# A recommender tower's sums over d as three fp32r matmuls over split operands

### Which function is being tuned?

```python
def _cin_layer(X0, Xi, W, b):                     # W: (H, F0 * Fi)
    Wr = W.reshape(H, F0, Fi)
    return jnp.einsum('hjk,bjd,bkd->bhd', Wr, X0, Xi) + b[None, :, None]

e = jnp.stack([tbl_f[ids[:, f]] for f in range(39)], axis=1)   # (1024, 39, 16) float32
Xi = X0 = e
res = []
for W, b in ((W0, b0), (W1, b1), (W2, b2)):       # H = 128 in each layer
    Xi = _cin_layer(X0, Xi, W, b)
    res.append(Xi.sum(axis=2))                    # the sum over d
h = jnp.concatenate([jnp.concatenate(res, axis=1), dense_ctx], axis=1)
h = jnp.maximum(h @ W_top1 + b_top1, 0.0)         # 400 -> 512
h = jnp.maximum(h @ W_top2 + b_top2, 0.0)         # 512 -> 256
return h @ W_top3                                 # (1024, 1)
```

### What was edited?

The operands of the sum over d are split into a high part, as fp32r, and a low part, the rest, as fp32r. ScalarE copies x2 of each tile to `x2_hi`, and the four diagonal tiles of a chunk at once to `diag_hi`; GpSimd subtracts these from the originals for `x2_lo` and `diag_lo`. The sum becomes three fp32r matmuls into the same place: high by high, high by low, low by high. `x0_diag` shrinks from eight tiles to four and comes free with GpSimd's subtraction, `x2` shrinks from four buffers to two, and the sums of tiles 4 and 5 move to slots 67 and 75.

```diff
+SPLIT_AT = (34, 57, 96, 136)
+X2_RING = 4
+X2_HI_AT, X2_LO_AT = 8, 9
-Y_AT = [42, 46, 50, 55] + [BANKS * (s + 2) + 4 for s in range(4, TILES)]
+Y_AT = [42, 46, 50, 55] + [67, 75] + [BANKS * (s + 2) + 4 for s in range(6, TILES)]
...
# SyncE, diagonal(k, c)
-                if not (once(chunk) and chunk < 2):
-                    sp.wait_ge(y_done, TPC * (chunk - 1))
+                if not (once(chunk) and chunk < 1):
+                    sp.wait_ge(diag_lo_set, chunk)
...
# GpSimd
+            def diag_low(k, c):
+                chunk = CHUNKS * k + c
+                gp.wait_ge(diag_hi_set, chunk + 1)
+                if not (once(chunk) and chunk < 1):
+                    gp.wait_ge(y_done, TPC * chunk)
+                gp.tensor_tensor(diag_lo[:, :], x0_diag[:, :], diag_hi[:, :].bitcast(F32),
+                                 ALU.subtract).then_inc(diag_lo_set, 1)
+            def x2_low(k, s):
+                g = TILES * k + s
+                gp.wait_ge(x2_hi_set, g + 1)
+                if not (once(g) and g < X2_RING):
+                    gp.wait_ge(y_done, g - X2_RING + 1)
+                gp.tensor_tensor(x2_lo[:, s % X2_RING, :], x2[:, s % 2, :], x2_hi[:, s % X2_RING, :].bitcast(F32),
+                                 ALU.subtract).then_inc(x2_lo_set, 1)
...
+                    if p - 2 in SPLIT_AT:
+                        diag_low(k, SPLIT_AT.index(p - 2))
+                    if q == X2_LO_AT and (s > 0 or not first):
+                        x2_low(k if s > 0 else k - 1, (s - 1) % TILES)
...
# ScalarE
+            def diag_high(k, c):
+                chunk = CHUNKS * k + c
+                act.wait_ge(diag_in[c % 2], 16 * TILE_ROWS * (2 * k + c // 2 + 1))
+                if not (once(chunk) and chunk < 1):
+                    act.wait_ge(y_done, TPC * chunk)
+                    act.wait_ge(diag_lo_set, chunk)
+                act.activation(diag_hi[:, :], x0_diag[:, :], ACT.Copy).then_inc(diag_hi_set, 1)
+            def x2_high(k, s):
+                g = TILES * k + s
+                act.wait_ge(joined, JOINS * (g + 1))
+                if not (once(g) and g < X2_RING):
+                    act.wait_ge(y_done, g - X2_RING + 1)
+                    act.wait_ge(x2_lo_set, g - X2_RING + 1)
+                act.activation(x2_hi[:, s % X2_RING, :], x2[:, s % 2, :], ACT.Copy).then_inc(x2_hi_set, 1)
...
+                    if p in SPLIT_AT:
+                        diag_high(k, SPLIT_AT.index(p))
+                    if q == X2_HI_AT and (s > 0 or not first):
+                        x2_high(k if s > 0 else k - 1, (s - 1) % TILES)
...
# VectorE, join
-                        dve.wait_ge(y_done, g - 3)
+                        dve.wait_ge(x2_lo_set, g - 1)
...
# TensorE, sum_over_d
-                    pe.wait_ge(diag_in[c % 2], 16 * TILE_ROWS * (2 * k + c // 2 + 1))
+                    pe.wait_ge(diag_lo_set, CHUNKS * k + c + 1)
...
-                pe.wait_ge(joined, JOINS * (g + 1))
-                pe.matmul(ps_y[:, 0:TILE_ROWS * JPAD], x2[:, s % 4, :],
-                          x0_diag[:, s % DIAG_RING].rearrange("p b j -> p (b j)"), start=True, stop=True).then_inc(y_done, 1)
+                pe.wait_ge(x2_lo_set, g + 1)
+                to = ps_y[:, 0:TILE_ROWS * JPAD]
+                hi = diag_hi[:, s % TPC].rearrange("p b j -> p (b j)")
+                lo = diag_lo[:, s % TPC].rearrange("p b j -> p (b j)")
+                pe.matmul(to, x2_hi[:, s % X2_RING, :], hi, start=True, stop=False)
+                pe.matmul(to, x2_hi[:, s % X2_RING, :], lo, start=False, stop=False)
+                pe.matmul(to, x2_lo[:, s % X2_RING, :], hi, start=False, stop=True).then_inc(y_done, 1)
```

More of the change, by code:

```diff
@@ L38 @@
 A_RING = 4
-DIAG_RING = 2 * TPC
 ACT_BANKS = (0, 2, 4, 6, 8)
@@ L160, in cin_tower @@
         dve_sum = sb("dve_sum", [P, 2, CHAINS, H])
-        x2 = sb("x2", [P, 4, H])
-        x0_diag = sb("x0_diag", [P, DIAG_RING, TILE_ROWS, JPAD])
+        x2 = sb("x2", [P, 2, H])
+        x2_hi = sb("x2_hi", [P, X2_RING, H], F32R)
+        x2_lo = sb("x2_lo", [P, X2_RING, H], F32R)
+        x0_diag = sb("x0_diag", [P, TPC, TILE_ROWS, JPAD])
+        diag_hi = sb("diag_hi", [P, TPC, TILE_ROWS, JPAD], F32R)
+        diag_lo = sb("diag_lo", [P, TPC, TILE_ROWS, JPAD], F32R)
         y_sb = sb("y_sb", [P, JPAD, BLOCK_ROWS])
@@ L264, in cin_tower @@
         joined = sem("joined")
+        diag_hi_set = sem("diag_hi_set")
+        diag_lo_set = sem("diag_lo_set")
+        x2_hi_set = sem("x2_hi_set")
+        x2_lo_set = sem("x2_lo_set")
         diag_in = [sem(f"diag_in{i}") for i in range(2)]
@@ L384, in _ @@
             sp.dma_start(ident_sb[:, :], ident).then_inc(consts_in, 16)
-            for i in range(DIAG_RING):
+            for i in range(TPC):
                 sp.dma_start(x0_diag[:, i], mask).then_inc(mask_in, 16)
@@ L418, in diagonal @@
                 sp.nop(nofuse=True)
-                if not (once(chunk) and chunk < 2):
-                    sp.wait_ge(y_done, TPC * (chunk - 1))
+                if not (once(chunk) and chunk < 1):
+                    sp.wait_ge(diag_lo_set, chunk)
                 for r in range(TILE_ROWS):
                     rows = slice(D * r, D * r + D)
-                    sp.dma_start(x0_diag[rows, TPC * (c % 2):TPC * (c % 2 + 1), r, 0:F],
+                    sp.dma_start(x0_diag[rows, :, r, 0:F],
                                  x0_t[rows, TPC * c:TPC * (c + 1), 0:F]).then_inc(diag_in[c % 2], 16)
@@ L454, in _ @@
             sp.wait_ge(x0_set, ETR)
-            sp.wait_ge(mask_in, 16 * DIAG_RING)
+            sp.wait_ge(mask_in, 16 * TPC)
             for c in range(1, CHUNKS):
@@ L480, in _ @@
                              allow_slow_non_contiguous=True).then_inc(dense_in, 16)
-            sp.wait_ge(y_done, TILES * BLOCKS - TPC)
+            sp.wait_ge(diag_lo_set, CHUNKS * BLOCKS)
             sp.dma_start(wt2, w_top2).then_inc(wt2_in, 16)
@@ L542, in block_of @@
             def block_of(k, gathered, prepares, gathers):
+                first = once(k) and k == 0
                 for p in range(SLOTS):
+                    s, q = divmod(p, BANKS)
+                    if p - 2 in SPLIT_AT:
+                        diag_low(k, SPLIT_AT.index(p - 2))
+                    if q == X2_LO_AT and (s > 0 or not first):
+                        x2_low(k if s > 0 else k - 1, (s - 1) % TILES)
                     if once(k) and k == BLOCKS - 1 and p == TOP_HI_AT[0]:
@@ L583, in _ @@
             block_of(BLOCKS - 1, 0, False, False)
+            x2_low(BLOCKS - 1, TILES - 1)
             gp.wait_ge(top_hi, 6)
@@ L765, in scored @@
                                ACT.Copy).then_inc(y_out_set, 1)
+            x2_high(BLOCKS - 1, TILES - 1)
             last = slice(HALF + HEAD_COLS, 2 * HALF)
@@ L818, in join @@
                     if not early:
-                        dve.wait_ge(y_done, g - 3)
+                        dve.wait_ge(x2_lo_set, g - 1)
                 cols = slice(JOIN_COLS * step, JOIN_COLS * (step + 1))
-                dve.tensor_reduce(x2[:, s % 4, cols], terms[:, s % 2, cols, :], AX.X, ALU.add).then_inc(joined, 1)
+                dve.tensor_reduce(x2[:, s % 2, cols], terms[:, s % 2, cols, :], AX.X, ALU.add).then_inc(joined, 1)
             def block_of(k, first, prepares):
@@ L848, in block_of @@
                     if q in JOIN_AT and s > 0:
-                        join(k, s - 1, JOIN_AT.index(q), first and s - 1 < 4)
+                        join(k, s - 1, JOIN_AT.index(q), first and s - 1 < 2)
                     if q in JOIN_AT and s == 0 and not first:
```

### What does the profiler show before the change?

How to read it: one execution, slowest core, us unless ns; L and a number is a source line. 1 busy time by engine, 2 the same in 40 slices (tenths; PEclk the granted TensorE clock), 3 DMA queues, 4 the chain that set the end, 5 groups by cost and what they waited for, 6 DMA issues and landing times. The chain is left out here.

```text
span 1330.4 us, 25926 instructions
## 1 busy us (share of the span) xinstructions
PE 1241.5 (93%) x5752; PEld 1005.9 (76%) x5752; DVE 1126.3 (85%) x2786; ACT 1066.5 (80%) x3063; POOL 897.6 (67%) x796
## 2 busy tenths in 40 slices
PE   0189999999999999999999999999999999999999
PEld 0167777887778877887778787787778877887776
DVE  0279999899988999799988999889988999989980
ACT  2168898789887898789887898888987998879872
POOL 7479769785787759875787758875697745444420
PEclk9989999999999999999999999999999999999999
DMA  7133223221322213221321213221232212211100
GB/s 236 37 86 81 52 58 77 59 59 38 83 67 53 53 48 81 62 52 34 84 72 46 64 50 75 58 55 43 71 75 48 64 42 80 61 52 45 38 17 1
DMA packets 78559, 81.67 MB, mean 61 GB/s; under 512 B 39573, under 2 KB 46313, under 8 KB 77905
## 3 DMA queue, kind: packets, MB, share of 16 engines
q1 hardware_dynamic: 65958, 74.64, 20.0%
q0 software_dynamic: 12320, 5.61, 3.5%
q10 hardware_dynamic: 156, 0.24, 0.1%
HBM read 11.96 MB, written 0.00 MB: 9 GB/s over the span
## 5 line engine op out<-in xcount | busy, mean ns | idle before, releaser
L690 ACT ACTIVATE terms<-ps_t,x_t 128x128 f32<-128x128 f32 x2560 | 865.4, 558 | 115.1 <-DVE x L821 59.6
L846 DVE SCALAR_TENSOR_TENSOR dve_sum<-ps_t,x_t,dve_sum 128x128 f32<-128x128 f32 x1920 | 546.4, 342 | 77.1 <-PE ps_t L1029 71.5
L1027 PE MATMUL ps_t<-w_hi,x_hi 128*128 128x512 f32 (+1 forms) x1280 | 526.6, 411 | 19.7 <-DVE terms L846 7.4
L1029 PE MATMUL ps_t<-w_hi,x_lo 128*128 128x512 f32 (+1 forms) x1280 | 498.7, 390 | 0.0
L1028 PE MATMUL ps_t<-w_lo,x_hi 128*128 128x512 f32 (+1 forms) x1280 | 498.2, 389 | 0.0
L357 POOL TENSOR_TENSOR z_lo<-z,z_hi 117x512 fp32r<-117x512 f32 (+1 forms) x216 | 281.5, 1303 | 250.1 <-ACT z_hi L634 247.9
L821 DVE TENSOR_REDUCE x<-terms 128x64 f32<-128x1408 f32 x256 | 411.5, 1608 | 0.0
L1027 PEld LDWEIGHTS ps_t<-w_hi,x_hi 128*128 128x128 f32 x1280 | 241.6, 189 | 84.9 <-DVE terms L846 17.8
L492 POOL DMA_INDIRECT emb<-in_tbl,ids_cur x273 | 267.1, 979 | 55.7 <-issue 46.8
L345 POOL TENSOR_TENSOR z<-x_shifted,x_copies 117x512 f32<-117x512 f32 x215 | 280.5, 1305 | 29.9 <-DMA x_shifted<-x 29.0
L1029 PEld LDWEIGHTS ps_t<-w_hi,x_lo 128*128 128x128 f32 x1280 | 240.8, 188 | 51.6
(11 more groups left out here) (118 smaller groups left out, 650.7 us busy)
## 6 DMA issues: line engine op xcount, KB each, us to landing
x_shifted<-x SPq DMA_DIRECT2D x663, 78.0 KB
x_copies<-x SPq DMA_DIRECT2D x93, 78.0 KB
emb<-in_tbl,ids_cur POOLq DMA_INDIRECT x273
x_diag<-x_t SPq DMA_DIRECT2D x256, 9.8 KB
y_sb<-in_w SPq DMA_DIRECT2D x1, 2496.0 KB, 11.2
w_sb<-in_w SPq DMA_DIRECT2D x1, 2496.0 KB, 17.2
z_lo<-z_hi POOLq DMA_DIRECT2D x32, 78.0 KB
x<-x SPq DMA_DIRECT2D x7, 312.0 KB
```

The lines of the kernel that those rows point to most:

```text
L690: ins = act.activation(terms[:, s % 2, :, JB * n + x], ps_t[place_of("bank", p)][:, H * x:H * (x + 1)], ACT.Copy, scale=x0_t[:, s, j:j + 1])
L846: dve.scalar_tensor_tensor(to, t_j, x0_t[:, s, j:j + 1], b1_sb[:, :] if n == 0 else mine, ALU.mult, ALU.add).then_inc(dve_steps, 1)
L1027: pe.matmul(ps, x1_hi[:, cols], w1_hi[:, js], start=True, stop=False)
L1029: pe.matmul(ps, x1_lo[:, cols], w1_hi[:, js], start=False, stop=True).then_inc(bank_done, 1)
```

### How long did it take before?

| | |
|---|---|
| median of 3 runs | 1333.55 us (1332.85 to 1333.59) |
| profiled execution, its own time | 1332.24 us |
| its span | 1330.4 us |
| PE (TensorE) busy | 1241.5 us (93%) |
| DVE (VectorE) busy | 1126.3 us (85%) |
| ACT (ScalarE) busy | 1066.5 us (80%) |
| POOL (GpSimd) busy | 897.6 us (67%) |
| mean granted TensorE clock | 0.997 of full speed |

### What was predicted before the run?

TensorE, busy 157.4 of 160 us, was taken as the steady pace; its sum saves 14 us over 128 tiles, 5 us of which return as new stalls, giving 1324 us, 8 times in 10 between 1316 and 1338.

### Did it help?

The edit cost 6.7% of the run time.

The changed kernel takes 1422.8 us against 1333.57 us: the ratio is 1.0668, 95% interval [1.0655, 1.0682], so it is slower by 89 us. The forecast was 1324 us. The span of the profiled execution went from 1330.4 to 1419.0 us.

What follows compares the result with a forecast made beforehand.

Steps and rivals of the forecast that it cites:

- The price of the sum: TensorE, each of 128 tiles: three fp32r matmuls cost 0.43 us against 0.54 for the fp32 sum, 14 us less in all.
- The prices of the added instructions: Per 16 tiles, ScalarE's copies add about 9 to 15 us and GpSimd's subtractions about 20 us.
- the room on GpSimd: Steady stage: GpSimd reaches 139 of 160 us, below TensorE; 3 us bursts mostly eat z_hi waiting; new TensorE stalls cost 5 us.
- The end of the kernel: Kernel's end: changes by less than 1 us, since the last sum waits behind other matmuls.
- The rival that was named: ScalarE, waiting in order for join and z, becomes the pace at 1% over TensorE's: some 1345 us; slower overall: 0.17.

### Why was the prediction wrong?

The forecast was 1324 us; the kernel took 1422.8, against 1333.6 before.

The main cause: GpSimd works through its program in order, and the added subtractions (four of 2.95 us and sixteen of 0.47 us in a block, 19.3 us) were put largely where it had little time left, the stretch in which it also issues the gathers. It fell behind there, and TensorE stood for the sums, and for the banks and the z products that hung on GpSimd. With the subtractions cut to a fraction the kernel took 1368.4 us instead of 1422.8; with the subtractions whole and half of the gathers left out, 1372.6 us; with both, 1345.0 us, and the steady block fell from 163.8 to 152.9 us, against 152.2 before. (The last of these gathers less than the kernel before did, so it shows whose time it was, not what a repaired kernel would take.)

**The price of the sum was right.** The forecast was 0.11 us less of TensorE in each tile, 14 us in all; measured is 0.44 us for the three fp32r matmuls against 0.54 us for the fp32 one, 0.10 less, 13 us in all. Little of it was ever seen as time: with the subtractions and ScalarE's copies cut to a fraction and half of the gathers left out, the stretch from the first sum of the kernel to the first sum of the last block was 4.2 us shorter than before (1058.98 against 1063.14).

**The prices of the added instructions held in sum.** ScalarE's copy of the diagonal took 1.32 us (forecast 1.6), its copy of x2 0.34 us (0.16 to 0.56), in a block 10.7 us (9 to 15); GpSimd's subtractions took 2.95 us (3.3) and 0.47 us (0.3 to 0.5), 19.3 us (about 20).

**The step that failed is the room on GpSimd.** The forecast set about 20 us a block against a busy time of 119 in 160 us (a block had 152), counted on 250 us of waiting for z_hi to swallow bursts of 3 us, and so took only 5 us for new stalls of TensorE. The kernel lost 89 us although the sum saved some 13, so by these two numbers the stalls and what came with them cost some 102. The 119 and the 250 us are averages or sums over stages with different limits. Busy time by stage of the kernel before (stretch, us; busy PE, PEld, DVE, ACT, POOL; clock, DMA share, GB/s); the first row is a stretch without gathers, the others are the first 52 us of the gather stretch that follows, which runs to 753:

```profile
602.00:641.00 39.00, 38.23 (x177) 30.82 (x176) 35.95 (x93) 36.03 (x103) 18.03 (x15) 1.00 0.18 49
641.00:677.00 36.00, 35.62 (x156) 28.31 (x154) 35.11 (x90) 31.32 (x97) 31.42 (x29) 1.00 0.30 77
677.00:693.00 16.00, 14.71 (x64) 11.54 (x65) 13.06 (x33) 13.03 (x38) 14.60 (x13) 1.00 0.28 71
```

GpSimd was busy for 18.0 of 39 us in the one and for 46.0 of 52 in the other (94.2 of 113 in the whole gather stretch), where most gathers have 0.16 us of issue time or more beside them that is not counted as busy. Most of the waiting lay in the one, and three of the four diagonal subtractions of a block, after slots 34, 57 and 136, were put in the other (gathers run from slot 112 to slot 66 of the next block). The same stretches of the kernel after:

```profile
608.00:645.00 37.00, 33.15 (x149) 25.96 (x148) 30.84 (x79) 31.00 (x93) 32.90 (x31) 1.00 0.28 71
645.00:684.00 39.00, 37.69 (x180) 30.91 (x179) 35.04 (x90) 37.24 (x106) 24.24 (x21) 1.00 0.18 49
684.00:727.00 43.00, 37.64 (x163) 30.02 (x161) 36.67 (x93) 35.62 (x106) 39.48 (x36) 0.96 0.28 68
```

In the gather stretches (first and last row) GpSimd is busy for 72.4 of 80 us and TensorE loses 9.2 us; in the middle row, with one diagonal subtraction, TensorE loses 1.3 us of 39. From 727 to 773 us gathers run too, but there the next diagonal subtraction, the one after slot 34, starts only at 767.86: GpSimd is busy for 35.4 of 46 us and TensorE loses 1.1. So the loss goes with the diagonal subtractions among the gathers, and not with the gathers alone. The kernel after has a control of its own: the block before the last has no gathers in its later part, and it lost 5.2 us, where the blocks before it lost 11.

The Trainium skill, GPSIMD Engine Reference, section 4.1, puts two-input elementwise work on VectorE, as GpSimd takes about twice as long for it. The trace agrees: a subtraction of 512 columns took 1.30 us on GpSimd, and 0.68 us on VectorE in the seven times that VectorE made the same one.

**The end of the kernel was the second step that failed.** The forecast said it would change by less than 1 us. What follows the last sum did not change (37.3 us), but the last block ahead of it, for which the forecast had no term, lost 14.2 us. GpSimd's timeline there in the kernel after, then ScalarE's and TensorE's, and last the first memset in the kernel before:

```profile
1317.92 0.46 POOL L558 TENSOR_TENSOR x_lo<-x,x_hi 128x128 fp32r<-128x128 f32 x1 [1.77 <-ACT x_hi L703]
1327.49 0.46 POOL L558 TENSOR_TENSOR x_lo<-x,x_hi 128x128 fp32r<-128x128 f32 x1 [9.12 <-ACT x_hi L703]
1327.89 0.95 POOL L518 MEMSET x_copies<- 81x1024 f32 x1
...
1344.38 3.50 POOL L526 TENSOR_TENSOR z_lo<-z,z_hi 128x1536 fp32r<-128x1536 f32 x1
...
1355.77 2.89 POOL L549 TENSOR_TENSOR diag_lo<-x_diag,diag_hi 128x1280 fp32r<-128x1280 f32 x1
1358.61 0.46 POOL L558 TENSOR_TENSOR x_lo<-x,x_hi 128x128 fp32r<-128x128 f32 x1
```

```profile
1338.01 0.63 ACT L721 ACTIVATE z_hi<-z 81x512 fp32r<-81x512 f32 x1 [6.67 <-DMA z<-in_b_top]
```

```profile
1340.01 0.79 PE L1091 MATMUL ps_t<-w_hi,x_hi 128*128 128x512 f32 x1 [7.12 <-ACT terms L745]
...
1359.21 0.60 PE L1033 MATMUL ps_y<-diag_hi,x_hi 128*128 128x320 f32 x1 [5.27 <-POOL x_lo L558]
```

```profile
1241.71 0.98 POOL L506 MEMSET x_copies<- 81x1024 f32 x1
```

Before, GpSimd ran ahead and cleared the space for the dense input as soon as the last z was done, at 1241.7, 13.2 us before ScalarE's first copy of the top weights began (1254.95). Now the subtraction of a tile's x2 stands ahead of it in the program and waits 9.12 us for a copy by ScalarE, so the dense input lands late, ScalarE stands for it for 6.67 us, and TensorE for 7.12 us behind that. Then the last diagonal's subtraction stands behind the 11 us of subtractions for the top layers, and TensorE stands for 5.27 us more. An engine that could run ahead was tied to the tile. The runs that cut work fit this: the first of these two stalls stayed at 6.8 to 7.1 us in all of them, whatever was cut, and fell to 5.17 us where ScalarE and GpSimd did not wait for the join. But the order alone was not changed in a run: that it is the cause is read from the trace and not shown.

**The rival that was named was the wrong engine.** ScalarE as the pace was to give 1345 us; with its copies cut the kernel still took 1409.3 us, and with its wait for the join taken away 1412.3. On top of cut subtractions, cutting its copies brought another 11 us (1357.3 against 1368.4), and with half of the gathers left out as well 6.3 us.

**What stays open** is how the rest beyond GpSimd's part divides between ScalarE's copies, what is left of the cut instructions, and the new waits: with the subtractions and ScalarE's copies cut to a fraction and all gathers in place, the kernel still took 1357.3 us, 24 more than before. The change also halved the buffers of `x0_diag` and `x2`; no run put them back, but neither ScalarE's copy of the diagonal nor VectorE's reductions into `x2` have idle time before them in the kernel after (0.0 us each).

### What carries over to other kernels?

Read the room on an engine from the stretch in which its new work will stand, not from its busy share of a block: here GpSimd's 119 busy us of 160 hid a stretch at 46 of 52. In a fixed program by slots, look also at what the engine does after the new instruction, as everything behind it, here the z products and the clearing for the last layers, inherits its wait. A saving of 0.10 us a tile on the pacing engine is soon spent: one stall of 3 us for an operand costs what 30 tiles save.

### What was not expected of the hardware?

A stall can cost TensorE more than its length. In the kernel after, TensorE stood for some 2.96 us at the sum over d of tile 12 in each of six blocks, for its operand from GpSimd. Busy time by stage around one of these stalls (the clock is the third number from the end):

```profile
700.00:708.00 8.00, 8.00 (x36) 6.19 (x34) 6.83 (x20) 6.78 (x21) 7.62 (x8) 1.00 0.35 93
708.00:711.00 3.00, 0.10 (x1) 0.00 (x0) 2.03 (x3) 3.00 (x11) 2.92 (x2) 1.00 0.35 102
711.00:713.00 2.00, 1.93 (x6) 1.77 (x7) 0.00 (x0) 0.85 (x3) 1.89 (x2) 0.53 0.26 58
713.00:715.00 2.00, 2.00 (x8) 1.52 (x7) 0.27 (x2) 0.36 (x1) 1.83 (x3) 0.61 0.13 19
715.00:717.00 2.00, 2.00 (x11) 1.68 (x10) 1.74 (x8) 1.85 (x6) 1.70 (x2) 1.00 0.16 19
```

After TensorE stood still, the granted clock was about half, the lower of its two levels (1.2 of 2.4 GHz), and it was back at full by 715 us: from 711.95 on, 512-column matmuls started 0.43 us apart instead of 0.23. The nine matmuls from 711.07 to 714.51 took 3.44 us; at the spacing of the full clock, 3 x 0.147 + 6 x 0.23, they take 1.82 us. So this stall of 2.96 us cost 4.6 us of TensorE's time, an estimate from these spacings. The Trainium skill, TensorE: Matmul & The Clock Gate, section "Why this matters for your kernels", warns of such a drop after idle gaps between bursts of matmuls. The trace agrees for four of the kernel's six stalls of this kind. After the first two (2.98 and 2.96 us, ending at 224.2 and 384.6 us) the granted clock stayed at 1.00, and the nine matmuls took 1.91 us, so the length alone does not decide. Nor does the block lose all of it: the two blocks with such a stall at the full clock took 162.3 and 163.0 us, the four with the drop 163.4 to 163.8.
